# Mixture-of-experts rounds: routing in groups of four slots, rows turned two slots ahead

## The edit

Routing (choice, ranks, weights, places) is done for four slots at a time instead of two; result rows are held in a ring of 16 slots of their own. The rings of rows and first weights go from 6 to 8, of second weights from 3 to 4, of turned rows and of hidden values from 2 to 3. Rows are turned two slots ahead of their first product (one before), and the second product comes two slots after the first (one before). Registers are read from the table four slots at a time. The router columns are copied by GpSimd instead of ScalarE, and the last round leaves them out of the product. The queue loads the first weights of four slots and then their rows; the wait for the last scatters of the round before stands between the two. The slot table is computed with a slot per partition and spread to all partitions by one product.

```diff
-PAIRS = (SLOTS + 1) // 2
+GROUPS = (SLOTS + 3) // 4
...
-    RING = 6
+    RING = 8
+    HOLD = 4
...
+        self.w2 = sb("w2", [128, 4, HC, NE + D])
+        self.x_t = sb("x_t", [128, 3, 128])
+        self.h_t = sb("h_t", [128, 3, FF])
+        self.y = sb("y", [128, 4 * self.HOLD, NE + ROW])
...
+                if g == 0:
+                    for k in range(self.HOLD):
+                        if r:
+                            sp.wait_ge(S[f"routed{k}"], self.routed_to(r - 1, GROUPS - self.HOLD + k))
+                        else:
+                            sp.wait_ge(S[f"routed{k}"], self.at(f"routed{k}", 0))
+                for s in self.slots(g):
+                    k, n = s % R, self.number(r, s)
+                    if s >= R:
+                        sp.wait_ge(S["turned"], self.at("turned", n - R + 1))
+                        sp.wait_ge(S["y_out"], self.at("y_out", n - R + 1))
+                        if r + 1 < ROUNDS:
+                            sp.wait_ge(S["numbered"], self.at("numbered", self.group(r, (s - R) // 4) + 1))
+                        else:
+                            sp.wait_ge(S["placed"], self.at("placed", self.group(r, 0) + s - R + 1))
+                    sp.dma_start(self.x[:, k], P.rows[r % 2][bass.ds(at[s % 4], SLOT), :])\
+                        .then_inc(S[f"loaded{k}"], 16)
...
         def product2(r, s):
             n = self.number(r, s)
+            first = 0 if r + 1 < ROUNDS else NE
             pe.wait_ge(S["w2_out"], self.at("w2_out", n + 1))
+            if r + 1 < ROUNDS:
+                pe.wait_ge(S["headed"], self.at("headed", n + 1))
             pe.wait_ge(S["silued"], self.at("silued", n + 1))
             if s >= 2:
                 pe.wait_ge(S["y_out"], self.at("y_out", n - 1))
             for j in range(HC):
-                mm = nc.tensor.matmul(ps[:, Y + s % 2, 0:NE + D], self.h_t[:, s % 2, 128 * j:128 * j + 128],
-                                      self.w2[:, n % 3, j], start=(j == 0), stop=(j == HC - 1))
+                mm = nc.tensor.matmul(ps[:, Y + s % 2, first:NE + D], self.h_t[:, s % 3, 128 * j:128 * j + 128],
+                                      self.w2[:, s % 4, j, first:], start=(j == 0), stop=(j == HC - 1))
...
+            routed = r + 1 < ROUNDS
+            table(r)
             turn_x(r, 0)
+            turn_x(r, 1)
             for s in range(SLOTS):
                 product1(r, s)
-                if s + 1 < SLOTS:
-                    turn_x(r, s + 1)
-                if s:
-                    product2(r, s - 1)
-                if r + 1 < ROUNDS and s >= 3 and s % 2:
-                    ranks(r, (s - 3) // 2)
+                if s + 2 < SLOTS:
+                    turn_x(r, s + 2)
+                if s >= 2:
+                    product2(r, s - 2)
+                if routed and s >= 7 and s % 4 == 3:
+                    ranks(r, (s - 7) // 4)
+            if routed:
+                ranks(r, GROUPS - 2)
...
-            e = act.value_load(self.table[0:1, 0, s:s + 1], min_val=0, max_val=NE - 1)
-            if s >= 3:
-                act.wait_ge(S["summed"], self.at("summed", n - 2))
-            if r + 1 < ROUNDS:
-                nc.scalar.copy(self.w2[:, n % 3, :, 0:NE],
-                               P.w2_route[:, bass.ds(e, 1), :, NE * r:NE * r + NE].rearrange("p o j n -> p (o j) n"))
-            nc.scalar.copy(self.w2[:, n % 3, :, NE:NE + D],
-                           P.w2_exp[:, bass.ds(e, 1), :].rearrange("p o (j d) -> p (o j) d", j=HC))\
+            if s % 4 == 0:
+                e[:] = self.experts_of(mybir.EngineType.Activation, s)
+            if s >= 4:
+                act.wait_ge(S["summed"], self.at("summed", n - 3))
+            nc.scalar.copy(self.w2[:, s % 4, :, NE:NE + D],
+                           P.w2_exp[:, bass.ds(e[s % 4], 1), :].rearrange("p o (j d) -> p (o j) d", j=HC))\
...
+                silu(r, s)
                 if s + 1 < SLOTS:
                     copy_w2(r, s + 1)
-                if routed and s >= 3 and s % 2:
-                    half_tanh(r, (s - 3) // 2)
-                silu(r, s)
-                if s:
-                    scale_y(r, s - 1)
+                if routed and s >= 7 and s % 4 == 3:
+                    half_tanh(r, (s - 7) // 4)
+                if s >= 2:
+                    scale_y(r, s - 2)
...
+        def copy_head(r, s):
+            n = self.number(r, s)
+            if s % 4 == 0:
+                e[:] = self.experts_of(mybir.EngineType.Pool, s)
+            if s >= 4:
+                pool.wait_ge(S["summed"], self.at("summed", n - 3))
+            nc.gpsimd.tensor_copy(self.w2[:, s % 4, :, 0:NE],
+                                  P.w2_route[:, bass.ds(e[s % 4], 1), :, NE * r:NE * r + NE]
+                                  .rearrange("p o j n -> p (o j) n")).then_inc(S["headed"], 1)
+
+        def numbers(r, g):
+            slots = self.slots(g)
+            k, m, h = slots.start % R, len(slots), self.held(slots.start)
+            pool.wait_ge(S["y_out"], self.at("y_out", self.number(r, slots.stop)))
+            nc.gpsimd.tensor_copy(self.y[:, h:h + m, NE + D + 1:NE + D + 2], self.x[:, k:k + m, D + 1:D + 2])\
+                .then_inc(S["numbered"], 1)
+
+        def route(r, s):
+            g = s // 4
+            n = self.group(r, g)
+            if s % 4 == 0:
+                pool.wait_ge(S["numbered"], self.at("numbered", n + 1))
+                pool.wait_ge(S["weighed"], self.at("weighed", n + 1))
+                pool.wait_ge(S["placed"], self.at("placed", n + 1))
+            h = self.held(s)
+            pool.indirect_dma_start(P.rows[(r + 1) % 2], bass.IndirectOffsetOnAxis(self.place[:, h:h + 1], 0),
+                                    self.y[:, h, NE:NE + ROW], None).then_inc(S[f"routed{g % self.HOLD}"], 16)
+
+        for r in range(ROUNDS - 1):
+            pool.wait_ge(S["tabled"], self.at("tabled", r + 1))
+            copy_head(r, 0)
+            for s in range(SLOTS):
+                if s + 1 < SLOTS:
+                    copy_head(r, s + 1)
+                if s % 4 == 2 and s >= 6:
+                    numbers(r, (s - 6) // 4)
+                if s >= 9:
+                    route(r, s - 9)
...
-            own.after(V.tensor_tensor(b, o, by_slot(v), ALU.mult))
-            own.after(V.tensor_reduce(self.found[:, 1], b, AX.X, ALU.add))
...
+            V.tensor_tensor(self.spread[:], P.col("ident")[:, None, 0:SLOTS].to_broadcast([128, 3, SLOTS]),
+                            self.found[:, 3:6].rearrange("p (k o) -> p k o", o=1).to_broadcast([128, 3, SLOTS]),
+                            ALU.mult).then_inc(S["spread"], 1)
+            dve.wait_ge(S["shown"], self.at("shown", r + 1))
+            own.mark(V.tensor_copy(self.table[:, 0], ps[:, RANK, 0:SLOTS]))
+            own.after(V.tensor_scalar(self.table[:, 1], ps[:, RANK, SLOTS:2 * SLOTS], float(SLOT), None, ALU.mult))
...
+            own.after(V.tensor_tensor(eq, eq, wide(m2), ALU.is_equal))
+            V.tensor_tensor(self.chosen[:, 0:m], eq, wide(self.valid[:, s:s + m]), ALU.mult).then_inc(S["chosen"], 1)
...
+                if s + 2 < SLOTS:
+                    copy_x(r, s + 2)
...
-                if s % 2 == 0 and s >= 4:
-                    place(r, s // 2 - 2)
-                if s % 2 == 0 and s >= 2:
-                    choose(r, s // 2 - 1)
+                if s >= 8 and s % 4 == 0:
+                    place(r, (s - 8) // 4)
+                if s >= 6 and s % 4 == 2:
+                    choose(r, (s - 6) // 4)
```

More of the change, by code:

```diff
@@ L1721, in __init__ @@
             self.base[n] = 0
+        for k in range(chunks):
+            self.S[f"loaded{k}"], self.base[f"loaded{k}"] = P.loaded[k], 48
         def sb(name, shape, dt=F32):
@@ L1727, in __init__ @@
         self.w1 = sb("w1", [128, R, FF])
[L1728 to L1738, removed]
+        self.w2 = sb("w2", [128, 4, HC, NE + D])
+        self.x_t = sb("x_t", [128, 3, 128])
+        self.h_t = sb("h_t", [128, 3, FF])
+        self.y = sb("y", [128, 4 * self.HOLD, NE + ROW])
+        self.place = sb("place", [128, 4 * self.HOLD], I32)
+        self.mx = sb("mx", [128, 4, 4])
+        self.sh = sb("sh", [128, 4, NE])
+        self.eq = sb("eq", [128, 4, NE])
+        self.ex = sb("ex", [128, 4, NE])
+        self.to = sb("to", [128, 4, NE])
+        self.chosen = sb("chosen", [128, 4, NE], BF16)
         self.count = sb("count", [128, 6, NE])
-        self.big = sb("big", [128, 4, SLOTS, NE])
-        self.found = sb("found", [128, 4, SLOTS])
+        self.both = sb("both", [128, 2, NE])
+        self.of = sb("of", [128, 2, NE])
+        self.found = sb("found", [128, 6])
+        self.spread = sb("spread", [128, 3, SLOTS], BF16)
         self.valid = sb("valid", [128, SLOTS])
@@ L1751, in number, with group, slots, held @@
         return SLOTS * r + s
-    def pair(self, r, p):
-        return PAIRS * r + p
+    def group(self, r, g):
+        return GROUPS * r + g
+    def slots(self, g):
```

(161 more changed lines are left out.)

86 lines of the change are left out of this document (41 added, 45 removed).

## What the kernel has to compute

```python
def _unipool_layer(xt, router, W1, W2):
    logits = xt @ router
    probs = jax.nn.softmax(logits, axis=-1)
    w = jnp.max(probs, axis=-1)
    idx = jnp.argmax(probs, axis=-1)
    def body(acc, params):
        w1, w2, i = params
        h = jax.nn.silu(xt @ w1) @ w2
        sel = jnp.where(idx == i, w, 0.0)
        return (acc + sel[:, None] * h, None)
    out, _ = jax.lax.scan(body, jnp.zeros_like(xt), (W1, W2, jnp.arange(W1.shape[0])))
    return out
...
for router in routers:          # four rounds, xt is 2048 x 128, W1 is 16 x 128 x 512, W2 is 16 x 512 x 128
    xt = _unipool_layer(xt, router, W1, W2)
```

## The kernel as it stood

| | us |
|---|---|
| median of 3 runs | 1642.46 (1641.69 to 1653.18) |
| profiled execution, its own time | 1651.54 |
| its span | 1649.8 |
| slot table of the first round written, of the fourth | 1229.0, 1538.1 |
| last read of the table by ScalarE | 1612.2 |
| TensorE busy over the span | 1212.6 |
| VectorE, ScalarE, GpSimd busy | 904.1, 671.8, 212.6 |
| scaling of a slot's result on ScalarE (mean) | 0.381 |
| number copy on GpSimd (mean) | 0.206 |

### Its profile

The page is one execution under the profiler, slowest core; times in us unless marked ns, Lnnn a source line. Parts: engine busy times, 40 slices in busy tenths (PEclk is TensorE's granted clock), DMA queues, the critical chain, the costliest instruction groups (busy, mean ns, idle before and its releaser), DMA issues. The chain is left out here.

```text
span 1649.8 us, 27389 instructions
## 1 busy us (share of the span) xinstructions
PE 1212.6 (74%) x9493; PEld 876.9 (53%) x9493; DVE 904.1 (55%) x2730; ACT 671.8 (41%) x1303; POOL 212.6 (13%) x318
## 2 busy tenths in 40 slices
PE   5878688566778888786875567788968757588681
PEld 2545454244545655454542345456767757477581
DVE  5665466754475544554677544755345656656412
ACT  3322254352244443222543522444326646366361
POOL 1000000000000001000000000000012323323332
PEclk7678697775589978775886765799559979899796
DMA  9990000000000000000000000000014435355352
GB/s 353 379 392 11 1 2 1 1 1 1 1 0 1 2 7 8 1 1 1 1 1 0 1 1 1 1 2 1 8 30 134 133 97 144 90 142 131 116 166 77
DMA packets 67400, 100.59 MB, mean 61 GB/s; under 512 B 8699, under 2 KB 30715, under 8 KB 66878
## 3 DMA queue, kind: packets, MB, share of 16 engines
q1 hardware_dynamic: 62782, 89.54, 17.4%
q0 software_dynamic: 4480, 9.30, 1.6%
HBM read 54.38 MB, written 44.41 MB: 60 GB/s over the span
## 5 line engine op out<-in xcount | busy, mean ns | idle before, releaser
L594 DVE TENSOR_REDUCE arena<-ps 128x8 f32<-128x512 f32 x128 | 87.7, 685 | 121.6 <-PE ps L492 120.5
L384 POOL TENSOR_SCALAR var<-moments 128x4 f32<-128x4 f32 x44 | 11.2, 255 | 1085.9 <-DVE moments L372 1085.9
L665 ACT ACTIVATE arena<-arena 128x512 f32<-128x512 f32 x128 | 80.5, 630 | 158.7 <-DVE arena L597 158.3
L1807 PE MATMUL ps<-e_x_t,e_w 128*128 128x128 f32 x992 | 142.7, 289 | 3.1 <-DVE e_x_t L1974 3.1
L1818 PE MATMUL ps<-e_w,e_h_t 128*128 128x144 f32 x992 | 143.6, 289 | 0.0
L1807 PEld LDWEIGHTS ps<-e_x_t,e_w 128*128 128x128 f32 x992 | 127.8, 200 | 6.2 <-DVE e_x_t L1974 5.8
L1818 PEld LDWEIGHTS ps<-e_w,e_h_t 128*128 128x128 f32 x992 | 130.0, 192 | 0.0
L1974 DVE COPY e_x_t<-ps 128x128 f32<-128x128 f32 x124 | 36.0, 290 | 159.1 <-PE ps L1799 158.8
L524 PE MATMUL ps<-v_pairs,arena 128*64 128x18 f32 x2048 | 92.4, 227 | 28.2 <-DVE arena L608 22.9
L508 PE MATMUL ps<-causal,ident_bf 128*128 128x512 bf16 x256 | 92.8, 450 | 24.5 <-ACT arena L671 19.7
L1920 POOL DMA_INDIRECT rows<-e_y,e_place x93 | 89.2, 959 | 155.0 <-DVE e_place L2021 140.2
(11 more groups left out here) (422 smaller groups left out, 2388.3 us busy)
## 6 DMA issues: line engine op xcount, KB each, us to landing
rows<-zero SPq DMA_DIRECT2D x128, 260.0 KB, 7.9
e_w<-in_w SPq DMA_DIRECT2D x124, 256.0 KB, 2.8
e_x<-rows SPq DMA_DIRECT2D x124, 65.0 KB, 2.6
w_exp<-in_w SPq DMA_DIRECT2D x1, 4096.0 KB, 19.7
rows<-e_y,e_place POOLq DMA_INDIRECT x93, 3.0
w_exp<-in_cols SPq DMA_DIRECT2D x1, 1328.0 KB, 13.1
w_exp<-in_cols SPq DMA_DIRECT2D x1, 1152.0 KB, 8.1
xt_all<-in_xt SPq DMA_DIRECT2D x4, 256.0 KB, 11.0
```

Source lines behind the costliest of these rows:

```text
L594: own.after(nc.vector.tensor_reduce(mx[:, n % 2], sc, AX.X, ALU.max))
L665: nc.scalar.activation(prob[:, n % 2], prob[:, n % 2], ACT.Exp, scale=scale).then_inc(S["expd"], 1)
L1807: mm = nc.tensor.matmul(ps[:, H + s % 2, 128 * j:128 * j + 128], self.w1[:, s % R, 128 * j:128 * j + 128], self.x_t[:, s % 2], start=True, ...
```

## A guess before measuring

TensorE's pace of 1.98 us a slot plus stalls for row loads bounds routed rounds: about 85 us against about 87. With no net gain at the starts and about 8 us less in the last round: 1634 us, range 1612 to 1654.

## Timing with the edit

The kernel now needs 2.6% more time.

The changed kernel takes 1686.42 us (median of 4 runs, 1684.64 to 1693.83) against 1644.15 us before (4 runs of the same comparison): a ratio of 1.0255, 95% interval 1.0205 to 1.0306. The prediction was 1634 us, in a range of 1612 to 1654.

A forecast was written before the change was run, and what follows sets the result against it.

The forecast's parts named there:

- this chain: Routed rounds: row load waits for group scaling and GpSimd's number copy; 3.3 to 4.5 us less 1.05, six stalls a round.
- the two cases: Stall for rows in routed rounds, GpSimd possibly behind a scatter: 2.3 to 3.5 us, entered in the sum as 2.9.
- 3 us at the lower clock: Routed round: a term of 3 us for TensorE at its lower clock, in the sum of about 85 us.
- The sum for a routed round: 31 x 1.98 + 3 rank products + 3 lower clock + 6 x 2.9: about 85 us, against about 87.
- The strongest way to the other side: Routed rounds: GpSimd's router column copies stretch every stall to 5 us, time 1662 us; slower by over 1%: 0.11.
- The start of a round: Slot table 1.2 us shorter, four weight loads ahead of the first row load 2.5 us later: no net gain, three times.
- The last round: No routing, fewer register loads, narrower second product: from about 2.06 us a slot to TensorE's pace, about 8 us less.
- VectorE's small operations: Routed rounds, about 2.8 us a slot: they delay the copy a first product needs; the change takes VectorE off that path.

## Afterwards

### Why the prediction was wrong

**What the change did.** The main cause of the loss is a new wait. A row load of slots 4g+8 to 4g+11 needs the numbers of slots 4g to 4g+3 copied by GpSimd, as one group, while TensorE asks for the turned rows two slots ahead. From the end of the group's last second product to the turn it takes 4.3 us, and only 1.05 us of product lies in between. TensorE stands idle, in the first round 1.8 us at slot 8 and 3.5 us on average at slots 12, 16, 20, 24 and 28, and after each of these five it works at half clock for two groups of products. With a copy for each slot alone the kernel took 1631.0 us, with the turn back to one slot ahead alone 1627.1, with both 1608.8, against 1686.4 for the change and 1644 to 1650 before.

**The wait and its size: seen, priced a little low.** The prediction named this chain and gave 2.3 to 3.5 us for each wait, 2.9 in the sum. The trace of the first round shows 1.8 us once and 3.2 to 3.9 us five times, over three rounds some 2 us more a round than the sum had. GpSimd's scatter did stand in front, as the prediction said it may: 0.98 us of scatter and 0.24 of head copy (the copy of the router columns). With the number copy moved ahead of both, the wait was about 2 us and the kernel took 1651.7 us. The prediction took the mean of the two cases, but the upper one is the rule. At slot 20, for example, VectorE finishes the places of the rows to be scattered at 1290.27 and ScalarE the scaling at 1290.80, so GpSimd has started the scatter when the number copy falls due; only at slot 8 has no scatter begun yet.

**The step that failed: TensorE's clock behind each wait.** The sum had 3 us at the lower clock once a round, for the start, and nothing for the six waits. In the first round each of the five long waits is followed by products at half speed, 2.03 and 1.92 us instead of 1.15 and 1.05, and the next turn comes about 1.75 us late. The sum for a routed round was 85 us; with the measured sizes it is 31 x 1.98 + 3 + 3 + 1.8 + 5 x (3.5 + 1.75) = 95.4, and 99.5 with a wait at slot 4 that the prediction had not (2.37 us and 1.7 behind it). From slot 0's turn to the end of slot 30's second product the changed kernel took 100.3, 98.5 and 95.9 us in its three routed rounds, 40 us more than three times 85. By the spacing of the turns about 23 of them are lower clock behind the long waits, about 9 the wait at slot 4 and its clock, 6 the size of the waits; the rest is not assigned. The clock is the largest term, but not the only one: the time lies 52 us above the forecast, and 23 us less would still be outside the range. That the clock costs this much is read from the trace; no run took it away alone. The Trainium skill, "TensorE: Matmul & The Clock Gate", Part 1, states that the clock passes at either 1.2 or 2.4 GHz and falls when the engine has been idle; the trace agrees on both levels, 2.08 us for eight product passes at the start of a round and 1.05 in full run, and on the fall, which came behind fourteen of the fifteen long waits.

**The rival's price.** The strongest way to the other side was every wait at 5 us through GpSimd's copies of the router columns. Five of six waits did cost 5.25 us (3.5 + 1.75), but through the scatter and the clock; a head copy takes 0.24 us. Its time of 1662 us was also too low for its own terms: 6 x (5 - 2.9) = 12.6 us a round are 38 us on top of 1634, 1672. The forecast itself was some 6 us above its terms, which give 1642.5 - 3 x 2 - 8 = about 1628 unless the starts of the rounds, called no net gain, are counted as a loss.

**The start of a round: mis-sized.** The prediction added 2.5 us for the weight loads that go ahead; the first turn came 10.0 us after the table instead of 4.8. The lines of the start, changed kernel:

```profile
1225.79 0.18 DVE L2044 TENSOR_SCALAR e_table<-ps 128x31 int32<-128x31 f32 x1
...
1229.74 1.92 SPq L1798 DMA_DIRECT2D e_w<-in_w  x4
1231.98 1.88 SPq L1815 DMA_DIRECT2D e_x<-rows  x4
...
1235.75 0.74 PE L1834 MATMUL ps<-w,e_x 128*128 128x128 f32 x2 [10.11 <-DMA e_x<-rows]
```

and before:

```profile
1228.97 0.19 DVE L1958 TENSOR_TENSOR e_table<-e_found,slot_row 128x31 int32<-128x31 f32 x1
...
1230.79 0.36 SPq L1772 DMA_DIRECT2D e_w<-in_w  x1
...
1231.34 0.34 SPq L1781 DMA_DIRECT2D e_x<-rows  x1
...
1233.82 0.47 PE L1799 MATMUL ps<-w,e_x 128*128 128x128 f32 x1 [13.10 <-DMA e_x<-rows]
```

Eight registers instead of two are now read ahead of the first load, and it is issued 3.95 us behind the table instead of 1.8; then four weight loads go first, 2.24 us instead of 0.55; then the rows need 3.8 us behind 1 MB of weights instead of 2.5. By slot 8's turn the deficit has shrunk from 5.2 to 3.3 us. With the first four slots' rows loaded in turn with their weights, the first turn came 3.1 us earlier, slot 4's turn only 0.3, and the kernel took 1699.6 us.

**The last round: right in kind, from a wrong reading.** The prediction took 64 us for 31 slots, 2.06 us a slot. But that stretch holds 469 matmuls, at 17 a slot 27.6 slots, so the pace before was 2.3 us and there was more to gain than 8 us. From the first turn to the last the round got 6.6 us shorter, 1.90 us from turn to turn where nothing waits, with a second product of 128 columns instead of 144; six waits of 0.7 to 1.9 us remained. A start 5.5 us and an end 2.1 us longer took the gain back.

**The gain that was hidden.** The prediction held that VectorE's small operations cost the routed rounds part of their 2.8 us a slot. With both parts of the new wait undone a slot takes 2.20 us, 88.9 us from table to table instead of 103.0. So the rest of the change is worth some 40 us (1608.8 against 1650.1). The turn two slots ahead, which the prediction counted on the side of the gain, is not in it: with a number copy for each slot it cost 22 us. Which part of the rest brings how much is open.

### What to carry to other kernels

Before deepening a pipeline, follow each buffer round its ring: when does the last reader let go, what stands between that and the refill, and how much work is queued ahead of the one who asks for it? Turning two slots ahead with a ring of eight that comes free four at a time left 1.05 us of work between release and request, less than the 2.08 us of one row load, although the ring had grown from six. A small copy that releases a load belongs ahead of bulk work in its engine's order: moving it ahead of one scatter and one copy of 0.24 us was worth some 35 us. And a wait of TensorE is priced with the slower products that may follow it.

### What the runs showed of the hardware

- Idle time and clock: of fifteen waits of 3.17 to 4.08 us in the changed kernel fourteen were followed by half clock and one of 3.35 us was not (next turn 2.15 us later). With a number copy for each slot two of 1.85 and 1.89 us were too (the next turn 3.35 and 3.77 us later), while one of 2.57 us in the kernel before was not (next turn 2.23 us later). The length of a wait alone does not tell.
- A row load of 65 KB was used 2.08 us behind its issue with nothing ahead of it, and 4.15 us behind four loads of 256 KB (one case). The Trainium skill, "DMA: Bandwidth & Descriptors", "Anatomy of one DMA — SWDGE (gpsimd) path", gives about 2.0 us fixed for a DMA issued by GpSimd; the scatters, which GpSimd issues here, took a median of 2.4 us from issue to landing, and the row load, issued by SyncE, comes near the same figure.
- Reading registers from the table: 0.30 us for one load of four values on SyncE and a median of 0.87 us for the second, where single values took 0.27 and 0.26. Eight values cost 1.17 us in loads instead of about 2.1, but all of it now lies ahead of the first load of a round.
